# Moving the feed-forward rounding work within each step of the last stage, and another PSUM bank for the mix product

## The diff under test

The bank of `apply` (the mix product) in the steps before the tail is 1 in place of 6. TensorE does `f_out` after `f_hidden` and not before half A's first variance. ScalarE does `round_out`, the copy of `f_out`'s product to fp16, after the table load, `f_std` and `round_hidden`. VectorE does `attention_added` before `f_bias`, and `relu` (with its cast to fp8) as the last work of the step. What is computed stays the same; the tail steps keep their order.

```diff
--- before.py
+++ after.py
@@ -779,7 +779,7 @@
 
         VAR_BANK, H_BANK, OUT_BANK, VK_BANK = 0, 3, 6, 7
         KV_BANKS = (2, 0)
-        APPLY_BANKS, RESTORE_BANKS = (OUT_BANK, 0), (OUT_BANK, 1)
+        APPLY_BANKS, RESTORE_BANKS = (1, 0), (OUT_BANK, 1)
         KW, MIX = slice(WIDE, WIDE + FULL), slice(WIDE + FULL, WIDE + 2 * FULL)
         MIX_B = slice(WIDE + 2 * FULL, WIDE + 2 * FULL + 1)
 
@@ -1025,13 +1025,13 @@
                 def steps():
                     log_exp_tables = False
                     for step in range(TAIL):
-                        round_out(step)
                         stds = any(chunk(step, stage) is not None for stage in (B_VAR, A_VAR, A_VAR2))
                         if stds and not log_exp_tables:
                             act.preload_act_table_set("natural_log_exp_and_others")
                             log_exp_tables = True
                         f_std(step)
                         round_hidden(step)
+                        round_out(step)
                         f_square(step)
                         if (task := chunk(step, A_VAR)) is not None:
                             std(MLP, task)
@@ -1179,7 +1179,6 @@
                         if step == A_HIDDEN:
                             prepare_weights()
                         f_variance(step)
-                        f_out(step)
                         if (task := chunk(step, A_VAR)) is not None:
                             var(MLP, task)
                         if (pair := finished(step)) is not None:
@@ -1187,6 +1186,7 @@
                             pe.matmul(psum[0:WIDE, VK_BANK, KW], vk[:], w_ff[:], start=True, stop=True).then_inc(S["kw"], 1)
                         apply(step)
                         f_hidden(step)
+                        f_out(step)
                         if (task := chunk(step, A_VAR2)) is not None:
                             var(ATTN, task)
                         restore(step)
@@ -1372,8 +1372,8 @@
                             dve.wait_ge(S["vk"], CHUNKS * pair + CHUNKS)
                             dve.tensor_tensor(vk[:], psum[0:WIDE, VK_BANK, 0:WIDE], head_mask[:], ALU.mult)\
                                 .then_inc(S["vk_masked"], 1)
+                        attention_added(step)
                         f_bias(step)
-                        attention_added(step)
                         feed_forward_added(step)
                         feed_forward_norm(step)
                         if (pair := finished(step)) is not None:
@@ -1383,7 +1383,6 @@
                             c, b = task, task % 2
                             dve.wait_ge(S["centred"], c + 1)
                             dve.tensor_copy(t_at(c), psum[0:FULL, OUT_BANK, 0:CHUNK]).then_inc(S["t_ready"], 1)
-                        relu(step)
                         if (task := chunk(step, A_VAR)) is not None:
                             normalised(MLP, task, normed_mlp[:, task % 2])
                         if (pair := finished(step)) is not None:
@@ -1408,6 +1407,7 @@
                                 dve.tensor_tensor(out, sums, both, ALU.add).then_inc(S["kv_copied"], 1)
                         if (task := chunk(step, A_VAR2)) is not None:
                             normalised(ATTN, task, normed[:, task % RING])
+                        relu(step)
                     for step in range(TAIL, STEPS):
                         attention_added(step)
                         feed_forward_norm(step)
```

## The program it belongs to

```python
x = x + h                                                      # end of the first part
x = x + gelu(layernorm(x) @ w1 + b1) @ w2 + b2                 # half A: 48 -> 192 -> 48
qkv = ln_t(x) @ Wqkv + bqkv                                    # 6 heads, linear attention (no softmax)
attn = einsum('bhnd,bhmd->bhnm', q, k) * D ** -0.5
x = x + einsum('bhnm,bhmd->bhnd', attn, v) @ Wff + bff         # half B begins: the "mix"
z = relu(q_acc(q_mul(ln_t(x)) @ q_mul(W1).T + b1))             # q_mul: fp8e5, q_acc: fp16
x = x + q_acc(q_acc(q_mul(z) @ q_mul(W2).T) + b2)
```

## Baseline

| | us |
|---|---|
| time, median of 3 (3293.04 to 3298.33) | 3296.51 |
| the profiled execution's own time | 3300.32 |
| its span | 3298.6 |
| stretch 3080 to 3120: TensorE busy of 40 | 37.93 |
| the same: ScalarE busy | 36.89 |
| the same: VectorE busy | 31.49 |
| the same: GpSimd busy | 17.38 |

### Profiler output for the unedited kernel

How to read it: one execution, slowest core, us unless ns; L and a number is a source line. 1 busy time by engine, 2 the same in 40 slices (tenths; PEclk the granted TensorE clock), 3 DMA queues, 4 the chain that set the end, 5 groups by cost and what they waited for, 6 DMA issues and landing times. The chain is left out here.

```text
span 3298.6 us, 48414 instructions
## 1 busy us (share of the span) xinstructions
PE 3163.6 (96%) x16286; PEld 2624.4 (80%) x16286; DVE 2784.5 (84%) x3432; ACT 2176.9 (66%) x3018; POOL 1772.6 (54%) x1194
## 2 busy tenths in 40 slices
PE   6899999999999999999999999999999999599987
PEld 3578888888888888888888888888888888365553
DVE  4689999989999999999998999999999999457776
ACT  3556666666666666666666666666666666499985
POOL 4465555555555555555555555555555555344431
PEclk8899999999999999999999999999999999699998
DMA  5011111111111111111111111111111112321101
GB/s 124 13 18 20 20 19 19 20 19 19 19 19 19 19 19 19 19 20 19 20 20 19 19 19 19 19 19 19 19 20 19 19 20 52 64 45 23 23 15 30
DMA packets 99122, 80.80 MB, mean 24 GB/s; under 512 B 43702, under 2 KB 98302, under 8 KB 99070
## 3 DMA queue, kind: packets, MB, share of 16 engines
q1 hardware_dynamic: 90814, 79.77, 15.4%
q10 hardware_dynamic: 8256, 0.38, 0.2%
HBM read 19.85 MB, written 14.49 MB: 10 GB/s over the span
## 5 line engine op out<-in xcount | busy, mean ns | idle before, releaser
L312 POOL TENSOR_TENSOR ratio_lo<-ratio,ratio_hi 120x784 fp32r<-120x784 f32 x400 | 691.0, 1747 | 703.8 <-ACT ratio_hi L505 703.8
L327 POOL TENSOR_TENSOR h_lo<-h,h_hi 120x784 fp32r<-120x784 f32 x384 | 658.3, 1734 | 447.2 <-ACT h_hi L546 447.2
L108 PE MATMUL banks<-ratio_hi,taps_hi 120*96 120x392 f32 x2400 | 837.0, 349 | 24.0 <-DVE group_sum L622 11.4
L108 PE MATMUL banks<-ratio_lo,taps_hi 120*96 120x392 f32 x2400 | 834.7, 348 | 0.0
L108 PE MATMUL banks<-ratio_hi,taps_lo 120*96 120x392 f32 x2400 | 833.0, 347 | 0.0
L108 PE MATMUL banks<-h_hi,taps_hi 120*96 120x392 f32 x2316 | 801.3, 346 | 0.0
L108 PE MATMUL banks<-h_lo,taps_hi 120*96 120x392 f32 x2316 | 800.7, 346 | 0.0
L108 PE MATMUL banks<-h_hi,taps_lo 120*96 120x392 f32 x2316 | 797.2, 344 | 0.0
L505 ACT ACTIVATE ratio_hi<-ratio 120x784 fp32r<-120x784 f32 x400 | 322.2, 853 | 712.0 <-DMA ratio<-ratio 707.7
L591 DVE SCALAR_TENSOR_TENSOR banks<-banks,rinv 96x784 f32<-96x784 f32 x384 | 375.8, 979 | 160.4 <-ACT rinv L486 160.4
L108 PEld LDWEIGHTS banks<-ratio_hi,taps_hi 120*96 120x96 f32 x2400 | 389.4, 162 | 78.9 <-issue 28.4
(11 more groups left out here) (186 smaller groups left out, 3738.1 us busy)
## 6 DMA issues: line engine op xcount, KB each, us to landing
ratio<-ratio SPq DMA_DIRECT2D x400, 63.0 KB
h<-h SPq DMA_DIRECT2D x384, 63.0 KB
xn<-x_scratch SPq DMA_DIRECT2D x32, 147.0 KB
h_scratch<-h SPq DMA_DIRECT2D x64, 73.5 KB
h_in<-h_scratch SPq DMA_DIRECT2D x16, 294.0 KB, 5.4
out<-result SPq DMA_DIRECT2D x16, 294.0 KB, 3.9
x_in<-in_x SPq DMA_DIRECT2D x16, 168.0 KB, 5.1
x_scratch<-in_x SPq DMA_DIRECT2D x8, 294.0 KB, 6.1
```

The costliest lines, as they stand in the source:

```text
L108: last = pe.matmul(out, T[taps][:, kind, t, :], v[:, g * BLOCKS:(g + 1) * BLOCKS, at:at + SIDE], start=(n == 0), stop=(n == 3 * TAPS - 1))
L312: pool.tensor_tensor(inner_half(ratio_lo, k), rows_of(half(ratio[:, n % 2], k)), inner_half(ratio_hi, k).bitcast(F32), ALU.subtract).then_ ...
L327: pool.tensor_tensor(inner_half(h_lo, k), rows_of(half(h[:, n], k)), inner_half(h_hi, k).bitcast(F32), ALU.subtract).then_inc(S["h_lo_read ...
```

## Timing with the edit

The kernel now needs 1.0% more time.

The changed kernel took 3328.55 us (median of 4, 3323.36 to 3331.62) against 3295.88 us (median of 4, 3293.04 to 3298.33) for the kernel before: 1.0101 times, 95% interval 1.0089 to 1.0114, so 32.7 us slower. The profiled execution of the changed kernel has a span of 3321.6 us and is the fastest of its four, and that of the kernel before (3300.32 us) is slower than all its timed ones; the account by steps is therefore nearer to the low end of the loss: from the copy `y` (of the hidden product to fp16) of step 18 to that of step 39 it went from 249.5 to 276.5 us, 27 us more, while the first GELU had started 4.5 us earlier (2858.16 against 2862.67 us).

A forecast was written before the change was run, and what follows sets the result against it. A loop from table load through copy `o`, restoring matmul and GELU was to bound the step: 13.6 against 12.70 us, 14 us over 16 steps, plus one or two later. Forecast 3311.5 us, range 3301 to 3320; 0.85 slower.

The forecast's parts named there:

- What paced the old step: Usual step before the change: ScalarE paces its 12.70 us, back to back but for 0.57 us waiting for `f_out`.
- What bounds the new step: Loop from table load through copy `o`, restoring matmul, hidden matmuls and GELU: 4.65 + 6.2 + 2.76 = 13.6 us.
- The term for the wait: Restoring matmul waits in bank 6 for copy `o`, starting 4.65 us after the table load: about 0.9 us more per step.
- The number of steps: 16 steps with both GELU and `f_out` lose 14 us; five later steps without GELU may add one or two.
- The step that failed: TensorE's granted clock: the prediction's sum gave it no term and no size.
- The other side: Restoring matmul and work behind have slack; ScalarE regains 0.57 us in each of 16 steps: 3287.5 us; chance faster 0.07.

## Looking back

### Why the prediction had the right side and half the size

**Main cause.** The change put ScalarE's copy of the feed-forward output product (`o`) behind the table load, three operations for the standard deviation and the copy of the hidden product (`y`). The output product still lay in PSUM bank 6, and the next user of that bank, TensorE's restoring matmul, had to wait for the copy: 1.54 us in each step. With only the order of the two copies swapped, `o` first, the wait fell to 0.51 us and the time from 3328.55 to 3294.97 us, equal to the 3295.59 us of the kernel before beside it. The cause is thus the place of that copy, not the other bank of the mix product and not the late relu; with the relu put back alone the kernel took 3330.03 us. Of the 32.7 us lost, about 22 are the wait itself and about 11 a lower granted clock of TensorE that came with it (below). The output product was not tried in a bank of its own; that bank 6 ties the restoring matmul to the copy rests on the recorded wait, on the kernel's own rule that TensorE waits for a bank's last reader, and on what the swap did to that wait.

**What paced the old step: wrong by the trace, without harm to the sum.** I said that ScalarE paced the old step at 12.70 us. The trace of the kernel before shows a loop of that length through TensorE and VectorE, while ScalarE waits 0.57 us in each step:

```profile
3079.60 0.97 PE L1111 MATMUL banks<-w_kv,normed 112*98 112x224 f32 x4 [0.69 <-DVE std_newton L1303]
...
3086.20 0.82 PE L1174 MATMUL banks<-t_attn,restoring 114*112 114x392 f32 x2
...
3087.06 0.57 DVE L1344 TENSOR_TENSOR result<-banks,r 112x392 f32<-112x392 f32 x1 [1.19 <-PE banks L1174]
...
3090.06 1.62 DVE L1363 CAST act<-z 128x1176 fp8e5<-128x1176 f16 x1
...
3091.60 0.55 DVE L1303 SCALAR_TENSOR_TENSOR std_newton<-banks,std_sq 112x392 f32<-112x392 f32 x1
...
3092.30 0.97 PE L1111 MATMUL banks<-w_kv,normed 112*98 112x224 f32 x4 [0.69 <-DVE std_newton L1303]
```

TensorE runs without a recorded wait from the second keys-and-values product (L1111) to the restoring matmul (6.60 us), VectorE from there without a further wait to `std_newton` (5.40 us), and that releases L1111 again (0.70 us): 12.70 us. The one place where ScalarE may touch this loop is the copy `o` itself: the mix product starts at 3084.29 us, 0.05 us after `o` ends. This is read from the trace and was not tested by a run. The forecast takes the old step at its measured length, so the error did not enter the sum.

**What bounds the new step: right.** I said that moving the copy would free ScalarE's idle 0.57 us but close a longer loop: `o`, restoring matmul, the fixed chain of TensorE to half A's hidden matmuls, GELU, table load, `o`. The changed kernel has no wait before `o` any more and the new wait of 1.54 us where it was put. ScalarE waits 0.24 us before GELU, where I had about half a microsecond, and 1.48 us for the copy `t` ahead of a square, which I did not have.

**The term for the wait: a little short.** I forecast that the step would grow by 0.9 us; it grew by 1.11, to 13.81 us. The start of the restoring matmul was right (4.58 us after the table load, 4.65 forecast). What I left out is a second wait of 0.35 us in the loop: half A's output matmuls wait for VectorE's copy `t` out of bank 6. VectorE came to it late because it had itself waited for the restoring matmul, and because the operation ahead of `t`, the last product of a normalisation with rounding to fp8 (`quant`), took 0.95 us in place of 0.57 while GpSimd's product `scaled` ran. The Trainium skill, page "SBUF — State Buffer", section "Who interferes with whom", says that a VectorE instruction with two SBUF inputs contends with a GpSimd instruction that reads SBUF; the trace agrees, as `quant` has two such inputs and took 0.57 us both with `o` one place earlier and with `o` one place later on ScalarE, where the overlap was at most 0.12 us.

**The number of steps: too small a sum at the end.** I counted the wait in the 16 steps that hold both halves (19 to 34) and gave the later ones one or two microseconds. In a run that computes one variance product three times over to fill TensorE's wait, with the clock at 1.00 up to step 39, steps 20 to 33 were longer than before by 15.7 us together and steps 34 to 37 by 1.4, 1.6, 1.8 and 1.1 us, 6 us together. Half A runs out there, so the old steps were shorter (11.65, 11.39, 8.79 and 9.31 us), but the new one still has ScalarE's chain up to `o` in front of the restoring matmul. The wait alone is worth about 22 us by that run (3317.69 against 3295.59 us), where I had 15.

**The step that failed: the clock.** I took TensorE's clock for unchanged: it has no term in the sum. In the changed kernel the granted clock fell below 1.00 in five of the steps that had 1.00 before, for instance to 0.61 between 3056.7 and 3060.0 us, in part at the lower level of 1.2 GHz and not 2.4, where six matmuls took 3.40 us and not 2.20. Ahead of the falls TensorE had stood idle for 1.54 us at a time, and for 2.0 us in the late steps. With the wait filled by the product computed twice more, the clock stayed at 1.00 up to step 39 and the kernel took 3317.69 us, so the clock is about 11 us of the 32.7 (10.9 us between the medians, 6.4 us between the two profiled executions). The Trainium skill, page "TensorE: Matmul & The Clock Gate", section "Part 1: The HAM clock gate", says that the default state is throttled and that activity releases it; the run with the filled wait agrees, with the clock at 1.00 for more work.

**The range.** 3301 to 3320 us would have held the wait alone (3317.69 us), and missed because the clock has no term in the sum. The centre, 3311.5 us, was also about 6 us short of the wait alone.

**The other side.** The way to a faster kernel (the work behind the restoring matmul has slack) did not occur: with `o` 1.03 us earlier than in the changed kernel, the step was 1.38 us shorter.

### What to carry to other kernels

When an operation moves later within an engine's fixed order, look at the next writer of the PSUM bank that it reads, and compute the loop from there back to the operation; swapping two neighbours in one engine's order was worth 33 us here. Where TensorE has little room, as here with 37.9 of 40 us busy before, a new wait can cost more than its length because the granted clock falls: price it with matmuls at both levels, and test it by filling the wait with repeated matmuls. Two small waits in a loop do not simply add: a later start can remove an overlap and so take back most of the delay; here 0.43 us more before the restoring matmul made the step only 0.08 us longer.

### What the runs showed of the hardware that was not expected

- The granted clock fell to between 0.85 and 0.90 over five steps of the changed kernel, with waits of TensorE of 1.5 to 2 us and none longer, while steps with the same wait of 1.54 us kept 1.00 (steps 26 to 31). With `o` copied before `y` and waits of 0.5 us it stayed at 1.00 in steps 20 to 34 and fell to 0.88 in step 35, at a wait of 0.98 us.
- With `o` another 0.43 us later, four steps in a row took 15.3 us and later ones of the same work and the same waits of 1.97 us took 13.88 us, so two stretches of one kernel with the same waits can have different clocks. What decides in which steps it falls was not settled.
- `quant`, 112x392 with two inputs in SBUF, took 0.57 us alone and 0.93 to 0.95 us where GpSimd's product ran beside it. In the old kernel the normalisation of half A took 1.38 us beside that product and 0.57 us without it in the changed one, and the relu's cast 1.62 and 0.77 us.
